# A wait after every fourth scatter: GpSimd lets four table writes land before it issues the next four

## The chip, the cores and the metric

The kernel runs on one core of a Trainium2 chip. The core has five engines, each with its own instruction stream: TensorE (PE, with its weight loads PEld), VectorE (DVE), ScalarE (ACT), GpSimd (POOL) and SyncE (SP), which here only issues DMAs. They order themselves by semaphores. The metric is the time of one execution on the device in microseconds, lower is better.

## The reference

One transformer layer with adaptive layer norm, on x of 8 batches x 1024 tokens x 512. Attention (16 heads, causal) comes first, then a mixture of 32 experts with 256 places each, beside a shared expert. Cut to what the change touches:

```python
x = x + ga * attention(layernorm(x) * (1 + ca) + sa)
h = layernorm(x) * (1 + cb) + sb
scores = sigmoid(h @ gate_w.T)                    # 32 experts in 8 groups of 4
topk_idx, topk_w = route_tokens(scores, bias_corr)  # 4 experts a token
pos = running count of tokens per expert, in token order
valid = pos < 256
xe[e, pos] = h[token]                             # gather into the experts' places
ye = relu2(xe @ up_w) @ down_w
routed = sum over the 4 choices of ye[e, pos] * topk_w * 2.5, where valid
shared = relu2(h @ shared_up_w.T) @ shared_down_w.T
x = x + gb * (routed + shared)
```

## The kernel before, in words

The program has four stages: the QKV projections, the attention, "projection and routing", and the experts. The change lies in the third, in `project_programs` (from line 1641).

That stage works on 16 units of 512 tokens (`UNITS`; 8 batches in two halves, so `u = 2 * b + half`), each of four tiles of 128 tokens (`UT`). For each unit PE multiplies the attention's result by the output matrix (`project`), and turns the normalised rows (`turn`, line 2213), which feed the gate's logits, the shared expert's up and down products (line 2194) and the counting of places (`places`). DVE adds the residual and normalises (`attend`; the small chain of variance and deviation ends in line 2028, which writes `ffn_h`), chooses experts (`choose`, six steps) and computes each choice's place (`give_slots`, line 2131, which releases `slot_done`). The order is software-pipelined by hand: in the program's body `u`, the engines finish unit `u` and prepare unit `u + 1`.

POOL's part of body `u` is a straight list, in this order: `modulate` for unit `u + 1` (lines 1876 and 1878: three of the four tiles, times one modulation row, plus another; each tile waits for DVE's normalised rows and PE's `turn` waits for it), `normalise` for unit `u + 2` (lines 1887 to 1892: the attention rows times the inverse totals, split into a high and a low part for PE's `project` in the next body), and `scatter` for unit `u` (line 1915). `normalise` is absent from the bodies 14 and 15, `modulate` from body 15.

A scatter is an indirect DMA: it writes 128 pairs (token number, weight), one from each partition, to the places of `slot_info` in DRAM that `slot` names. A unit has 16 of them, four tiles times four choices, issued one behind the other. Each adds 16 to `scattered[half]` when it has landed. SP waits on that semaphore in its body `u`, for the unit two before, and passes it on to DVE by `slot_free`, so that slot and info tiles (two of each, by half) are written again only when they have been read. In unit 14 (`UNITS - 2`) four of the scatters come ahead of the modulate for unit 15 and twelve after it (`SCATTERED_AHEAD`).

After unit 15's scatters have landed SP reads the whole table back (line 1852, `exp_info`), DVE turns it into indices, and POOL's gathers (line 384) open the experts' stage, in which POOL also issues the indirect DMAs that add the experts' rows to `out` (line 1489). Their order there is POOL's program order.

Of the kernel before, what the change touches and what calls it, by code (L numbers as in the profile page):

```python
# [23 lines left out]
UT = UNIT // P  # L24
HALVES = S // UNIT
NE, NGR, EPG = 32, 8, 4
TOPG, TOPK = 4, 4
# [9 lines left out]
def raw(ap):  # L37

    return ap.bitcast(FP32)
# [1601 lines left out]
def project_programs(nc, x, o_dram, inv_dram, mod_dram, woT, bo, gateT, bias, upT, downT, h2_dram, info_dram, out, late, bridge, relay, e_upT, e_downT):  # L1641
# [6 lines left out]
    with ExitStack() as ctx:  # L1648
# [59 lines left out]
        consts, pool_own, mark = late.consts, late.pool_own, late.mark  # L1708
# [9 lines left out]
        h2_out, x_out, scattered = late.h2_out, late.x_out, late.scattered  # L1718
        UNITS = NB * HALVES
# [2 lines left out]
        PT = UT - 1  # L1722
        TURNS = ((), (0,), (1, 2), ())
        SCATTERED_AHEAD = TOPK
        CHOSEN_AHEAD, PLACED_AHEAD = {0: (0, 1), 1: (2,), 2: (3,), 3: (4, 5)}, 4
        DOWN_AT = {0: 0, 1: 1, 3: 2, 4: 3}
        FIRST_CHOICE = {1: (1,), 5: (2,), 7: (3, 4, 5)}
# [2 lines left out]
        def steps(eng, body):  # L1730

            for half in range(HALVES):
                body(0, half, True)
            for b in range(1, LAST):
                for half in range(HALVES):
                    body(b, half, True)
            for half in range(HALVES):
                body(LAST, half, half + 1 < HALVES)
# [118 lines left out]
        def gpsimd(pool):  # L1857
            pool.wait_ge(bridge.pv_done, CREDIT + WEIGHED)
            pool.wait_ge(bridge.o_out[0], CREDIT + 16 * GROUPS)
            pool.memset(ones[:, :], 1.0).then_inc(pool_own, 1)  # L1860
            pool.memset(before[:, :], 1.0).then_inc(pool_own, 1)
            pool.wait_ge(pool_own, CREDIT + 2)

            pool.affine_select(out=before[:, :], in_=before[:, :], compare_op=ALU.is_gt, fill=0.0, base=0,
                               pattern=[[1, P]], channel_multiplier=-1).then_inc(pool_own, 1)

            pool.iota(earlier_i[:, :, :], pattern=[[1, NGR], [-1, NGR]], base=0, channel_multiplier=0)
            pool.iota(iota_i[:, :], pattern=[[1, NE]], base=0, channel_multiplier=0)
            pool.iota(tok_i[:, :], pattern=[[P, UT]], base=0, channel_multiplier=1).then_inc(pool_own, 1)

            def modulate(b, half):
                u = b * HALVES + half
                for t in range(PT):
                    pool.wait_ge(norm_done, CREDIT + UT * u + t + 1)
                    ht = h2[:, t, :]
                    pool.tensor_tensor(ht, ht, mod[:, 1, :], ALU.mult).then_inc(mul_done, 1)
                    pool.wait_ge(mul_done, CREDIT + PT * u + t + 1)
                    pool.tensor_tensor(ht, ht, mod[:, 2, :], ALU.add).then_inc(h_done, 1)

            def normalise(u):  # L1880

                pool.wait_ge(o_in, CREDIT + 16 * (1 + GH) * (u + 1))
                pool.sem_inc(mark, 1)
                for g in range(NG):
                    full = o_full[g % 2]
                    own = CREDIT + 3 * NG * (u - 1) + NG + 3 * g
                    pool.tensor_tensor(full[:, :], raw(o_lo[:, g, :]), raw(o_hi[:, g, :]), ALU.mult).then_inc(o_own, 1)
                    pool.wait_ge(o_own, own + 1)
                    pool.sem_inc(mark, 1)
                    pool.tensor_copy(o_hi[:, g, :], full[:, :]).then_inc(o_own, 1)  # L1890
                    pool.wait_ge(o_own, own + 2)
                    pool.tensor_tensor(o_lo[:, g, :], full[:, :], raw(o_hi[:, g, :]), ALU.subtract).then_inc(o_own, 1)

            normalise(1)
            relay.scope.give_credit(pool)

            def body(b, half, more):
                u = b * HALVES + half
                if u == UNITS - 2:
                    scatter(u, half, 0, SCATTERED_AHEAD)  # L1900
                if more:
                    modulate(*((b, 1) if half == 0 else (b + 1, 0)))
                if half == 0 and not (isinstance(b, int) and b == LAST) or half == 1 and more:
                    normalise(u + 2)
                scatter(u, half, SCATTERED_AHEAD if u == UNITS - 2 else 0, UT * TOPK)
                if not more:
                    pool.wait_ge(up_done, CREDIT + UP * UNITS)
                    pool.iota(relay.iota_i[:, :], pattern=[[1, NK]], base=0, channel_multiplier=0).then_inc(relay.iota_done, 1)

            def scatter(u, half, first, end):  # L1910

                pool.wait_ge(slot_done, CREDIT + u + 1)
                pool.sem_inc(mark, 1)
                for j in range(first, end):
                    pool.indirect_dma_start(  # L1915
                        info_dram[:, :], bass.IndirectOffsetOnAxis(slot[half][:, j:j + 1].bitcast(U32), 0),
                        info[half][:, j, :], None, bounds_check=SLOTS - 1, oob_is_err=False).then_inc(scattered[half], 16)

            steps(pool, body)
            pool.wait_ge(h2_out, CREDIT + 16 * UNITS)  # L1920
            for e in range(RELAY_RING):
                relay.gather(pool, e, e, h2_dram)
            experts.gpsimd(pool)
# [384 lines left out]
def build(nc, x, cT, wmod, wqkvT, bqk, bv, woT, bo, gateT, bias, sh_upT, sh_downT, e_upT, e_downT, out):  # L2308
    mod_dram = nc.dram_tensor("mod_rows", [NB + 1, 6, D], FP32, kind="Internal").ap()
    qk_dram = nc.dram_tensor("qk_parts", [4, NB * NG, P, S], FP32, kind="Internal").ap()  # L2310
    v_dram = nc.dram_tensor("v_rows", [NB * NG, S, P], FP32, kind="Internal").ap()
    o_dram = nc.dram_tensor("o_parts", [NB * NG, P, S], FP32, kind="Internal").ap()
    inv_dram = nc.dram_tensor("inverse_totals", [NB * NG, S // UNIT, GH, UNIT], FP32, kind="Internal").ap()
    h2_dram = nc.dram_tensor("h2_rows", [T + CAP, D], FP32, kind="Internal").ap()
    info_dram = nc.dram_tensor("slot_info", [SLOTS, 2], FP32, kind="Internal").ap()
    with ExitStack() as ctx:
        relay = Relay(nc, ctx)
        late = Late(nc, ctx)
        bridge = Bridge(nc, late, ctx)
        project = project_programs(nc, x, o_dram, inv_dram, mod_dram, woT, bo, gateT, bias, sh_upT, sh_downT, h2_dram, info_dram, out, late, bridge, relay, e_upT, e_downT)  # L2320
        bridge.place(nc, ctx)

        def attention_of(before):
            return attention_programs(nc, x, qk_dram, v_dram, o_dram, inv_dram, mod_dram, woT, bo, gateT, sh_upT, bridge, before)

        run_stages(nc, x, cT, wmod, wqkvT, bqk, bv, mod_dram, qk_dram, v_dram, h2_dram, info_dram, out, bridge, attention_of, project)
# [32 lines left out]
```

## Time and profile before

| | us |
|---|---|
| median of 3 timed runs | 2979.07 |
| lowest and highest of them | 2978.61, 2992.3 |
| the profiled execution | 2963.68 |
| its span, first to last instruction | 2961.9 |
| granted TensorE clock of the span, mean | 0.991 of 2.4 GHz |

| engine | busy us | share | instructions |
|---|---|---|---|
| PE | 2876.0 | 97% | 16480 |
| PEld | 2159.7 | 73% | 16480 |
| DVE | 2185.0 | 74% | 5344 |
| ACT | 1342.0 | 45% | 2436 |
| POOL | 1841.5 | 62% | 1077 |

Busy time is the time in which an instruction of that engine ran; instructions that only issue a DMA from SP, touch a register or a semaphore are not counted. POOL's indirect DMAs are counted, with the time in which POOL makes their descriptors, not with the time of the transfer. In the chain that ended last, followed back from the last instruction, the experts' adding DMAs have 6% of the span and the profile names unit 15's scatters ahead of them. "Idle before" and the engine behind the arrow say how long an engine stood still ahead of an instruction and what released it; "issue" is time in which it waited for nothing that the profile shows.

### The profile page before, as it was taken

To read this page: it belongs to the slowest core of one execution; us is meant where nothing else is said; L and a number is where in the kernel's file an instruction comes from. 1 tells how busy PE (TensorE), PEld (TensorE's weight loads), DVE (VectorE), ACT (ScalarE), POOL (GpSimd) and SP (SyncE) were. 2 spreads that over 40 slices of the span, in tenths; PEclk is the share of its full clock that TensorE was granted. 3 is DMA by queue.
4 is the path that set the end of the run, shared out by engine and by line. 5 is a ranking of instruction groups with operands and counts; after the bars stand their busy time and mean duration, and the time that the engine had idled before them with its cause. 6 is when DMAs were issued, how large, how long until landed. Compare 5 with 4: busy or idle time off the path is not lost. (4 is left out here: it accounts for less than half of the span.)

```text
span 2961.9 us, 49807 instructions
## 1 busy us (share of the span) xinstructions
PE 2876.0 (97%) x16480; PEld 2159.7 (73%) x16480; DVE 2185.0 (74%) x5344; ACT 1342.0 (45%) x2436; POOL 1841.5 (62%) x1077
## 2 busy tenths in 40 slices
PE   8999999999999999999999989999999999989996
PEld 5788888766666666666666578888888888878775
DVE  6555555678878878788787688888888888857764
ACT  2222222256666666666666533323332333237664
POOL 1333222268888887888878156667666766755664
PEclk9999999999999999999999999999999999999998
DMA  7555555755566556655566242233323322249996
GB/s 254 207 183 202 189 191 184 226 135 117 132 137 138 117 117 136 137 134 117 121 138 153 85 143 90 83 103 111 100 76 110 115 89 83 75 129 238 239 232 115
DMA packets 281948, 420.53 MB, mean 142 GB/s; under 512 B 48463, under 2 KB 132687, under 8 KB 281742
## 3 DMA queue, kind: packets, MB, share of 16 engines
q1 hardware_dynamic: 259214, 384.22, 45.8%
q0 software_dynamic: 22528, 33.72, 6.0%
q8 instruction: 109, 1.79, 0.3%
q14 instruction: 97, 0.79, 0.1%
HBM read 263.38 MB, written 153.01 MB: 141 GB/s over the span
## 5 line engine op out<-in xcount | busy, mean ns | idle before, releaser
L247 DVE CUSTOM_DVE_ANT_0 att_ps_s<-att_ps_s,att_causal 128x512 f32<-128x512 f32 (+1 forms) x992 | 469.5, 503 | 173.5 <-PE att_ps_s L1304 169.6
L1166 ACT ACTIVATE att_pt<-att_ps_p 128x512 f32<-128x512 f32 (+1 forms) x1024 | 524.2, 588 | 140.1 <-PE att_ps_p L1389 107.1
L1304 PE MATMUL att_ps_s<-att_ks,att_qs 96*128 96x512 f32 x1488 | 511.7, 371 | 2.2 <-DVE att_lower L253 0.6
L1386 PE MATMUL att_ps_p<-att_qs,att_ks 98*128 98x512 f32 (+3 forms) x1536 | 495.6, 363 | 8.5 <-ACT att_pt L1166 7.9
L1098 POOL TENSOR_TENSOR att_pt<-att_pt 128x1024 f32<-128x1024 f32 (+2 forms) x153 | 331.2, 2165 | 161.0 <-PE att_ps_o L1330 139.2
L1105 POOL TENSOR_TENSOR att_gathered<-att_gathered,att_pt 128x2048 f32<-128x2048 f32 (+1 forms) x92 | 388.1, 4219 | 7.2
L1915 POOL DMA_INDIRECT slot_info<-ffn_info,ffn_slot x256 | 278.8, 1089 | 110.3 <-issue 76.5
L253 DVE TENSOR_REDUCE att_lower<-att_ps_s 128x1 f32<-128x512 f32 x496 | 339.5, 684 | 5.2 <-PE att_ps_s L1304 5.2
L1386 PEld LDWEIGHTS att_ps_p<-att_qs,att_ks 98*128 98x128 f32 x1536 | 270.6, 190 | 81.0 <-issue 34.7
L1304 PEld LDWEIGHTS att_ps_s<-att_ks,att_qs 96*128 96x128 f32 x1488 | 273.4, 189 | 74.8 <-DVE att_rowmax L247 28.5
L577 POOL TENSOR_TENSOR qkv_x<-qkv_x,qkv_mod 128x512 f32<-128x512 f32 x60 | 83.5, 1392 | 368.3 <-DVE qkv_x L671 368.3
L1330 PE MATMUL att_ps_o<-att_pt,att_vs 128*32 128x512 f32 (+3 forms) x3072 | 267.6, 489 | 0.0
L2194 PE MATMUL ffn_ps_m<-ffn_dn_hi,ffn_a_hi 128*128 128x512 f32 x512 | 205.5, 401 | 3.2 <-DVE ffn_att L145 2.6
L1330 PEld LDWEIGHTS att_ps_o<-att_pt,att_vs 128*32 128x32 f32 x3072 | 90.1, 109 | 157.8 <-issue 117.0
L2194 PE MATMUL ffn_ps_m<-ffn_hT_hi,ffn_up_hi_first 128*128 128x512 f32 x512 | 201.8, 394 | 0.0
L840 PE MATMUL qkv_ps_m<-qkv_hT_hi,qkv_w_hi 128*128 128x512 f32 x512 | 200.0, 391 | 1.4 <-DVE qkv_hT_lo L676 1.4
L2194 PE MATMUL ffn_ps_m<-ffn_dn_hi,ffn_a_lo 128*128 128x512 f32 x512 | 200.2, 391 | 0.0
L2194 PE MATMUL ffn_ps_m<-ffn_dn_lo,ffn_a_hi 128*128 128x512 f32 x512 | 199.9, 390 | 0.0
L2194 PE MATMUL ffn_ps_m<-ffn_hT_lo,ffn_up_hi_first 128*128 128x512 f32 x512 | 199.7, 390 | 0.0
L2194 PE MATMUL ffn_ps_m<-ffn_hT_hi,ffn_up_lo_first 128*128 128x512 f32 x512 | 199.7, 390 | 0.0
L840 PE MATMUL qkv_ps_m<-qkv_hT_hi,qkv_w_lo 128*128 128x512 f32 x512 | 199.4, 389 | 0.0
L840 PE MATMUL qkv_ps_m<-qkv_hT_lo,qkv_w_hi 128*128 128x512 f32 x512 | 199.3, 389 | 0.0
(311 smaller groups left out, 6600.2 us busy)
## 6 DMA issues: line engine op xcount, KB each, us to landing
att_qs<-qk_parts SPq DMA_DIRECT2D x96, 512.0 KB, 6.8
att_ks<-qk_parts SPq DMA_DIRECT2D x96, 512.0 KB, 12.9
qk_parts<-qkv_out_hi SPq DMA_DIRECT2D x128, 256.0 KB, 2.2
qk_parts<-qkv_out_lo SPq DMA_DIRECT2D x128, 256.0 KB, 2.4
qkv_x<-x SPq DMA_DIRECT2D x16, 1024.0 KB, 5.5
v_rows<-qkv_out_v SPq DMA_DIRECT2D x64, 256.0 KB, 2.3
att_vs<-v_rows SPq DMA_DIRECT2D x32, 512.0 KB, 16.1
o_parts<-att_o SPq DMA_DIRECT2D x64, 256.0 KB, 7.6
```

The costliest lines, as they stand in the source:

```text
L247: dve.tensor_tensor_reduce(part, part, self.causal[:, UNIT - (c1 - c0):UNIT], scale=1.0, scalar=MASKED, op0=ALU.add, op1=ALU.max, accum_ou ...
L253: dve.reduce_max(under[:, low:low + 1], part, axis=AX.X).then_inc(self.max_done, 1)
L577: pool.tensor_tensor(xt, xt, mod[:, 1, :], ALU.mult).then_inc(mul_done, 1)
L840: last = pe.matmul(ps_m[n % BANKS][:, :], w_part[:, k, (n % NG) * P:(n % NG + 1) * P], h_part[:, k, :], start=k == 0 and a + c == 0, stop= ...
L1098: pool.tensor_tensor(into, into, tile(c)[:, :, col:UNIT], ALU.add).then_inc(add_done, 1)
L1105: pool.tensor_tensor(into, into, tile(c)[:, :, col:UNIT], ALU.add).then_inc(add_done, 1)
L1166: act.activation(tile(c)[:, h, col:UNIT], ps_p[(NPROB * prev.g + n) % NP][:, col:UNIT], ACT.Exp, scale=float(HD) ** -0.5).then_inc(exp_don ...
L1304: pe.matmul(bank("s", cur.g, i)[:, 0:c1 - c0], qs[cur.slot][0:STACK, h, t * P:(t + 1) * P], ks[cur.slot][0:STACK, h, c0:c1], start=True, s ...
L1330: last = pe.matmul(ps_o[h * HD:(h + 1) * HD, col:UNIT], vs[group.slot][:, kt, h * HD:(h + 1) * HD], tile(c)[:, h, col:UNIT], start=kt == 0 ...
L1386: last = pe.matmul(part[:, i * (UNIT - col):(i + 1) * (UNIT - col)], ks[prev.slot][:, h + i, kt * P:(kt + 1) * P], qs[prev.slot][:, h + i, ...
L1915: pool.indirect_dma_start(info_dram[:, :], bass.IndirectOffsetOnAxis(slot[half][:, j:j + 1].bitcast(U32), 0), info[half][:, j, :], None, b ...
L2194: last = pe.matmul(bank, a[m], c[n], start=i + j == 0, stop=i + 1 == len(pairs) and j == 2)
```

## The change

In `scatter`, for all units but the last, POOL waits ahead of the scatters 4, 8 and 12 until all scatters before it in that unit (and in the earlier units of the same half) have landed. The `sem_inc` on `mark` gives the wait an instruction of its own to stand on, as elsewhere in this program. That makes three waits in each of the units 0 to 14. The scatters themselves, their order and their semaphore stay as they were.

```diff
         SCATTERED_AHEAD = TOPK
+        AT_ONCE = 4
...
                 pool.wait_ge(slot_done, CREDIT + u + 1)
                 pool.sem_inc(mark, 1)
                 for j in range(first, end):
+                    if u < UNITS - 1 and j and j % AT_ONCE == 0:
+                        pool.wait_ge(scattered[half], 16 * (UT * TOPK * (u // HALVES) + j))
+                        pool.sem_inc(mark, 1)
                     pool.indirect_dma_start(
                         info_dram[:, :], bass.IndirectOffsetOnAxis(slot[half][:, j:j + 1].bitcast(U32), 0),
                         info[half][:, j, :], None, bounds_check=SLOTS - 1, oob_is_err=False).then_inc(scattered[half], 16)
```

## Rows read from the trace of the kernel before

**Rows 1.** the page, part 1: busy time, share of the span, instructions of each engine.
```profile
PE 2876.0 (97%) x16480; PEld 2159.7 (73%) x16480; DVE 2185.0 (74%) x5344; ACT 1342.0 (45%) x2436; POOL 1841.5 (62%) x1077
```

**Rows 2.** what PE waited for, 1760 to 2660: us in total, times, longest.
```profile
PE ffn_ps_t L2213 <- DVE ffn_hT_lo L1996: 1.2, 1, 1.2
PE ffn_ps_t L2213 <- POOL ffn_h L1878: 0.9, 1, 0.9
...
PE ffn_ps_m L2194 <- ACT ffn_relu L1968: 0.7, 1, 0.7
```

**Rows 3.** stretches: length, busy us of PE, PEld, DVE, ACT, POOL, clock, DMA share, GB/s.
```profile
1760.00:2624.00 864.00, 861.87 (x4110) 699.69 (x4109) 706.93 (x1502) 284.52 (x500) 585.09 (x494) 1.00 0.32 99
2552.00:2571.00 19.00, 19.00 (x97) 15.62 (x96) 15.91 (x48) 10.59 (x18) 14.11 (x14) 1.00 0.02 2
2600.00:2624.00 24.00, 24.00 (x120) 18.86 (x119) 16.39 (x56) 11.77 (x21) 7.42 (x8) 1.00 0.70 220
2660.00:2961.00 301.00, 265.95 (x1592) 223.02 (x1590) 193.57 (x344) 191.98 (x315) 172.32 (x122) 0.95 0.86 208
```

**Rows 4.** POOL in order of time, one of 13 repeating units: start, duration, idle before.
```profile
2488.84 1.03 POOL L1915 DMA_INDIRECT slot_info<-ffn_info,ffn_slot  x1 [1.21 <-DVE ffn_slot L2131]
...
2509.88 0.97 POOL L1915 DMA_INDIRECT slot_info<-ffn_info,ffn_slot  x1 [0.30 <-issue]
2522.54 1.52 POOL L1876 TENSOR_TENSOR ffn_h<-ffn_h,ffn_mod 128x512 f32<-128x512 f32 x1 [11.69 <-DVE ffn_h L2028]
2524.14 1.35 POOL L1878 TENSOR_TENSOR ffn_h<-ffn_h,ffn_mod 128x512 f32<-128x512 f32 x1
```

**Rows 5.** what POOL waited for, 1740 to 2660.
```profile
POOL ffn_h L1876 <- DVE ffn_h L2028: 188.3, 15, 31.6
```

**Rows 6.** POOL from the last scatter of unit 13 to those of unit 15.
```profile
2569.11 0.97 POOL L1915 DMA_INDIRECT slot_info<-ffn_info,ffn_slot  x1 [0.30 <-issue]
2571.51 1.37 POOL L1915 DMA_INDIRECT slot_info<-ffn_info,ffn_slot  x1 [1.43 <-DVE ffn_slot L2131]
...
2577.29 1.14 POOL L1915 DMA_INDIRECT slot_info<-ffn_info,ffn_slot  x1 [0.30 <-issue]
2584.63 1.51 POOL L1876 TENSOR_TENSOR ffn_h<-ffn_h,ffn_mod 128x512 f32<-128x512 f32 x1 [6.20 <-DVE ffn_h L2028]
...
2624.79 0.97 POOL L1915 DMA_INDIRECT slot_info<-ffn_info,ffn_slot  x1 [15.24 <-DVE ffn_slot L2131]
...
2646.66 0.97 POOL L1915 DMA_INDIRECT slot_info<-ffn_info,ffn_slot  x1 [0.30 <-issue]
```

**Rows 7.** POOL: the shortest idle before a repeating modulate.
```profile
2226.44 1.53 POOL L1876 TENSOR_TENSOR ffn_h<-ffn_h,ffn_mod 128x512 f32<-128x512 f32 x1 [10.38 <-DVE ffn_h L2028]
```

**Rows 8.** PE's first turn of a repeating unit.
```profile
2527.27 0.60 PE L2213 MATMUL ffn_ps_t<-all_ident,ffn_h 128*128 128x128 f32 x4
```

**Rows 9.** DVE: unit 14's slots given, and small TENSOR_SCALARs beside scatters and alone.
```profile
2563.27 0.43 DVE L2104 TENSOR_SCALAR ffn_den<-ffn_den 128x4 f32<-128x4 f32 x1
...
2570.48 0.18 DVE L2131 SCALAR_TENSOR_TENSOR ffn_slot<-ffn_place,ffn_over 128x16 int32<-128x16 f32 x1
...
2582.19 0.17 DVE L280 TENSOR_SCALAR ffn_mv<-ffn_tmp 128x4 f32<-128x4 f32 x1
...
2619.83 0.17 DVE L2104 TENSOR_SCALAR ffn_den<-ffn_den 128x4 f32<-128x4 f32 x1
```

**Rows 10.** SP's read of the table after the last scatter.
```profile
2648.84 0.35 SPq L1852 DMA_DIRECT2D exp_info<-slot_info  x1
```

**Rows 11.** landing of the 64 gathers (min, median, max).
```profile
DMA to landing us min/median/max: 3.4/4.8/8.4
```

**Rows 12.** DMA issues: the adding scatters of the experts, us to landing.
```profile
out<-exp_y,exp_tok_add POOLq DMA_INDIRECT x64, 5.6
```

**Rows 13.** PE's first turn of the last unit.
```profile
2587.61 0.66 PE L2213 MATMUL ffn_ps_t<-all_ident,ffn_h 128*128 128x128 f32 x4 [0.95 <-POOL ffn_h L1878]
```

**Rows 14.** what PE waited for after 2655.
```profile
PE exp_ps_t L1596 <- DMA exp_xg<-h_rows,exp_tok_get: 14.5, 7, 4.5
```

## The prediction

> **What bounds the kernel now.** I read the shares by engine first, then what TensorE (PE) waited for in the stage that the diff touches, then GpSimd (POOL) there in order of time. PE is busy 97% of the span, VectorE (DVE) 74%, POOL 62% [rows 1]. In the projection and routing stage PE is the bound outright: of the 864 us from 1760 to 2624 it is busy 861.87, at a granted clock of 1.00, and its three waits sum to 2.8 us [rows 2, 3]. So POOL's time costs something there only where it makes PE wait, and no change of POOL's work before 2624 can win more than 2.8 us.
>
> In a repeating unit POOL modulates, splits the attention rows, then issues 16 scatters, from 2488.84 to 2509.88 + 0.97 = 2510.85 in the unit shown, each 0.30 us behind the one before. Then it idles 11.69 us, because the next modulate waits for DVE's normalised rows [rows 4]. Over the stage that wait is 188.3 us in 15 [rows 5]. Without the first (31.6) and the last (6.20, [rows 6]) it is 150.5 us in 13, mean 11.6; the shortest of the 13 is 10.38 [rows 7]. Behind the modulate there is a second slack: POOL finishes its first tile at 2524.14 + 1.35 = 2525.49, and PE turns that tile at 2527.27, 1.78 us later, without having waited [rows 4, 8]. A repeating unit therefore takes about 11.69 + 1.78 = 13.5 us more on POOL before PE notices.
>
> **The change, part by part.** It adds 45 waits, at scatters 4, 8 and 12 of units 0 to 14. Nothing is removed, no transfer is added, and no instruction moves to another queue. Each wait turns the gap of 0.30 us into W = (landing of the fourth scatter, from the end of its instruction) + (POOL's restart), and so delays what is queued behind it on POOL by D = 3 x (W - 0.30) a unit. Queued behind are the remaining scatters, then the modulate of the unit after next, then the split of attention rows and the next scatters. Who waits for these: PE for the modulate, SP for its store; DVE asks for a unit's landing only two units later.
>
> Restart: unit 14's slots are written at 2570.48 + 0.18 = 2570.66 and POOL, idle and waiting on that, issues at 2571.51, so 0.85 us [rows 6, 9]. Landing: the trace lists none for these scatters. The nearest row is the very last one, which ends at 2646.66 + 0.97 = 2647.63; SP, which waits for it to land, issues its read at 2648.84 [rows 6, 10], so the landing is at most 1.21 us from the end of the instruction. I take 1.21: W = 2.06, D = 3 x 1.76 = 5.3 us. That row had a nearly empty DMA beside it, and the waits of units 0 to 13 have the same: DMA share 0.02 from 2552 to 2571 in unit 13 [rows 3].
>
> Bounds of W: below, 0.30, if the four have landed before POOL could issue again; then D = 0. It could not pay below nothing, since the gap is already there and PE has only 2.8 us to give back. Above, the gathers of 256 KB, median 4.8 us from issue to landing in a stage with DMA share 0.86 [rows 3, 11]: less one instruction of 0.97 and with the restart W = 4.8 - 0.97 + 0.85 = 4.68, D = 13.1. Farther still, the adding scatters of 256 KB, 5.6 us [rows 12]: W = 5.48, D = 15.5. A scatter here moves 128 rows of 8 bytes; the row of its own kind is the nearest.
>
> The Trainium skill, page "DMA: Bandwidth & Descriptors", section "Anatomy of one DMA — SWDGE (gpsimd) path", puts the fixed cost of such a DMA near 2.0 us, most of it the receipt of the write, heaviest for HBM. The row's 1.21 us from the end of the instruction is 2.18 from its start, so the two agree if that cost counts from the start; counted from the end, an estimate by that page is W = 2.85, D = 7.7, and the sum below would be about +0.8 us in place of +0.5.
>
> Units 0 to 12: 5.3 us lie inside the idle 10.4 to 11.7. Cost 0. If that cover were gone, each us beyond D = 13.5 (12.2 in the unit with 10.38) would stop PE one for one.
>
> Units 13 and 14, the tight place: no rows are split there, unit 14's first four scatters stand between unit 13's 16 and the last modulate, and that modulate is one that PE already waits for, 0.95 us [rows 13]. Unit 13's scatters end at 2569.11 + 0.97 = 2570.08; unit 14's first could follow at 2570.38 but starts at 2571.51 for want of slots, which gives 1.13; its four end at 2577.29 + 1.14 = 2578.43, and POOL idles 6.20 before the modulate at 2584.63 [rows 6]. Slack 1.13 + 6.20 = 7.33 against D = 5.3: covered, with 2.0 us to spare. The four now end at 2578.43 + 5.3 - 1.13 = 2582.6, which laps over two small TENSOR_SCALARs of the chain that feeds the modulate (0.17 at 2582.19, and its neighbour, [rows 9]). Such an operation took 0.43 beside scatters and 0.17 with POOL idle [rows 9]; twice 0.26 is 0.5 us, on PE's path: **+0.5 us**. The Trainium skill (page "SBUF — State Buffer", section "Who interferes with whom") says that a DVE operation in a two-port mode and a GpSimd one exclude each other for the whole instruction; by that one of the two could wait up to a whole scatter, 0.97 us, and the term would be about +1.0. The rows bear the lock out, at less than a whole instruction.
>
> Unit 14: scatters 4 to 15 come after the modulate. The wait at 4 is for scatters issued before the modulate, so free. Those at 8 and 12 run beside SP's store and the experts' weights, DMA share 0.70 [rows 3], and could be slow. The last unit's scatters, which open the chain that sets the end, come after 15.24 us of idling for slots [rows 6]. With 8.4 us, the slowest gather [rows 11], for both: 2 x (8.4 - 0.97 + 0.85 - 0.30) = 14.0 < 15.24 - 0.85 = 14.4. Cost 0. Unit 15 has no waits, so the chain from its scatters to the experts keeps its length.
>
> Sum: +0.5 us on the profiled execution's 2963.68, 2964.2. The median of the timed runs is 2979.07, 15.4 above that execution for the same program, so I carry the difference over: **2979.6 us**.
>
> **Rivals.**
> (A) Only the tight place gives way. W between 2.73 and 4.68, for instance when the landing is that of the gathers. At D = 13.1 the last modulate is 13.1 - 7.33 = 5.8 us late, and the unit with 10.38 us adds 0.9: +6.7 us, 2986. For it: no row shows a landing of these scatters in mid-stage. Against: 1.21 us in the one row, and a DMA share of 0.02.
> (B) Slower: the landing becomes the bound of every unit. It decides from D = 13.5 a unit (W = 4.8); what lies beyond stops PE in all 14. At W = 5.48: 12 x 2.0 + 3.3 + 8.2 = +35.5 us, 3015. For it: 5.6 us is what a DMA from POOL took elsewhere [rows 12]; against: that one carries 256 KB, reads its target and has a busy DMA.
> (C) Faster: the waits move nothing in the stage, but the experts' stage starts in another phase and loses its waits for gathers, 14.5 us in 7 [rows 14], along with the 2.8: at most -17.3, 2962. Against: unit 15's scatters start on slots, whose time barely moves.
> (D) The waits never bind (W = 0.30): 2979.1, the same to any measurement.
>
> **How the numbers follow.** Forecast with D 0.84, A 0.07, B 0.06, C 0.03. I call 0.5% (15 us) what a measurement can tell from no change. Forecast, D and A lie inside it; of B, most is beyond; of C, a corner. Allowing for a timing that strays (the runs before span 13.7 us): faster 0.04, same 0.88, slower 0.08. Range 2974 to 2990: below, 2.8 us of PE waits and some of C; above, A with 2986 and a little of B.
>
> **What would show it.** Right: gaps of about 2 us before scatters 4, 8 and 12; POOL's idle before the repeating modulates down from 11.7 to 6 or 7; PE's waits to 2624 still near 3 us; unit 15's first scatter still released by slots. Wrong: a modulate released by POOL itself, PE waiting for POOL in the repeating units, or a gap over 4.8 us.

## The result, and the profile after

Changed kernel: median 2963.82 us of 8 runs (2954.59 to 2973.01); before: 2979.49 of 8 (2976.67 to 2992.33). Ratio 0.9931, 95% interval 0.9907 to 0.9955: faster by some 15 us, where 2979.6 was forecast. A repeat gave 0.9949 [0.9933, 0.9965].

The profiled execution of after says the opposite at first sight: 2973.01 us, against 2963.68 in the one shown of before. Why is the subject of this section and the next. First the rows that answer to those of before. Page, part 1 [rows 1], then what PE waited for from 1772 to 2672 (the last scatter starts at 2658.05), against [rows 2]:

```profile
PE 2884.4 (97%) x16480; PEld 2164.5 (73%) x16480; DVE 2179.5 (73%) x5344; ACT 1341.4 (45%) x2436; POOL 1835.6 (62%) x1077
```

```profile
...
PE ffn_ps_t L2217 <- DVE ffn_hT_lo L2000: 1.2, 1, 1.2
...
PE ffn_ps_m L2198 <- ACT ffn_relu L1972: 0.7, 1, 0.7
PE ffn_ps_t L2217 <- POOL ffn_h L1879: 0.6, 1, 0.6
```

Stretches of after, the stage (as [rows 3]) and the experts, columns as there:

```profile
1772.00:2636.00 864.00, 862.19 (x4112) 699.94 (x4111) 700.53 (x1502) 284.47 (x500) 578.18 (x494) 1.00 0.32 99
2672.00:2970.00 298.00, 262.94 (x1588) 219.06 (x1586) 192.38 (x340) 191.33 (x315) 173.97 (x121) 0.96 0.88 210
```

POOL in a repeating unit of after, in order of time (as [rows 4]), and its waits from 1752 to 2672 (as [rows 5]):

```profile
2500.56 1.03 POOL L1919 DMA_INDIRECT slot_info<-ffn_info,ffn_slot  x1 [1.22 <-DVE ffn_slot L2135]
...
2508.03 0.96 POOL L1919 DMA_INDIRECT slot_info<-ffn_info,ffn_slot  x1 [2.01 <-DMA slot_info<-ffn_info,ffn_slot]
...
2526.26 0.97 POOL L1919 DMA_INDIRECT slot_info<-ffn_info,ffn_slot  x1 [0.30 <-issue]
2534.20 1.51 POOL L1877 TENSOR_TENSOR ffn_h<-ffn_h,ffn_mod 128x512 f32<-128x512 f32 x1 [6.97 <-DVE ffn_h L2032]
```

```profile
POOL ffn_h L1877 <- DVE ffn_h L2032: 123.7, 15, 32.7
POOL slot_info L1919 <- DMA slot_info<-ffn_info,ffn_slot: 96.6, 44, 6.6
```

POOL at the tight place (as [rows 6]) and PE's first turn of the last unit (as [rows 13]):

```profile
2596.01 1.52 POOL L1877 TENSOR_TENSOR ffn_h<-ffn_h,ffn_mod 128x512 f32<-128x512 f32 x1 [2.69 <-DVE ffn_h L2032]
...
2613.56 0.97 POOL L1919 DMA_INDIRECT slot_info<-ffn_info,ffn_slot  x1 [2.84 <-DMA slot_info<-ffn_info,ffn_slot]
2624.92 0.97 POOL L1919 DMA_INDIRECT slot_info<-ffn_info,ffn_slot  x1 [6.56 <-DMA slot_info<-ffn_info,ffn_slot]
2636.17 0.97 POOL L1919 DMA_INDIRECT slot_info<-ffn_info,ffn_slot  x1 [5.62 <-DVE ffn_slot L2135]
```

```profile
2598.99 0.65 PE L2217 MATMUL ffn_ps_t<-all_ident,ffn_h 128*128 128x128 f32 x4 [0.62 <-POOL ffn_h L1879]
```

All of that came out as the prediction's steps have it: the wait costs a gap of 2.01 us, it eats POOL's idle (11.69 to 6.97), and PE is as busy as before. So against the execution shown of before nothing is won. From the start of the first scatter to that of the last, which is called the stage from here on, that execution takes 2646.66 - 1778.20 = 868.5 us, after takes 867.9.

What is different is the kernel before in its other executions. Profiled twice more, it took 882.4 and 887.8 us from the first scatter to the last. PE's waits of the repeat labelled again_before, 1760 to 2672, and two stretches of 600 us, again_before and then after_third_look (columns as in [rows 3]):

```profile
...
PE ffn_ps_t L2213 <- DVE ffn_hT_lo L1996: 4.7, 8, 1.2
PE ffn_ps_m L2194 <- issue: 2.6, 4, 1.2
PE ffn_ps_m L2194 <- ACT ffn_relu L1968: 2.3, 1, 2.3
PE ffn_ps_t L2213 <- POOL ffn_h L1878: 1.8, 1, 1.8
```

```profile
1900.00:2500.00 600.00, 594.18 (x2808) 480.49 (x2807) 484.51 (x1013) 192.22 (x338) 400.11 (x338) 0.99 0.31 96
```

```profile
1900.00:2500.00 600.00, 600.00 (x2856) 487.84 (x2855) 488.68 (x1037) 198.58 (x350) 404.77 (x345) 1.00 0.32 99
```

Where it starts is seen on DVE in again_before. DVE evicts the second projected tile (L145) 0.76 us late, put down to "remote". PE's last matmul of that tile, below it, ended at 1976.86 + 0.39 = 1977.25; DVE starts at 1978.80:

```profile
1977.34 0.69 DVE L151 BATCH_NORM_STATS2 ffn_stats<-ffn_x 128x6 f32<-128x512 f32 x1
1978.80 0.69 DVE L145 TENSOR_TENSOR ffn_att<-ffn_ps_m,ffn_bo 128x512 f32<-128x512 f32 x1 [0.76 <-remote]
```

```profile
1976.86 0.39 PE L2194 MATMUL ffn_ps_m<-ffn_wo_hi,ffn_o_lo 128*128 128x512 f32 x1
```

An engine reports a finished tile by raising a semaphore by one, called a count here. The trace holds the time at which counts of PE were raised. This one came at 1978.78, 1.53 us after the recorded end of its matmul; in after, and in the first profile of before, a count comes 0.01 us after. The next tile's count came at 1979.98, only 1.20 us later, where a tile takes 2.72 us: so the count was late and not the work. POOL was issuing its sixteen scatters throughout, the last from 1976.53 to 1977.51. Late eviction, late normalisation, late modulate, late turn: that unit takes 59.85 us, from its first up tile to the next unit's, instead of 59.23.

In unit 8, beside the scatters of unit 7, it is worse. ACT in again_before waits for PE's up tiles, the products with the shared expert's first matrix; below it PE's last matmul of the tile that ACT takes at 2219.62, issued on time, and one issued with a gap; then stretches around it:

```profile
2208.22 0.60 ACT L1968 ACTIVATE ffn_relu<-ffn_ps_m 128x512 f32<-128x512 f32 x1 [3.54 <-remote]
...
2216.03 0.60 ACT L1968 ACTIVATE ffn_relu<-ffn_ps_m 128x512 f32<-128x512 f32 x1 [6.17 <-remote]
...
2219.62 0.60 ACT L1968 ACTIVATE ffn_relu<-ffn_ps_m 128x512 f32<-128x512 f32 x1 [1.96 <-remote]
```

```profile
2210.78 0.39 PE L2194 MATMUL ffn_ps_m<-ffn_hT_hi,ffn_up_lo_first 128*128 128x512 f32 x1
...
2216.01 0.48 PE L2194 MATMUL ffn_ps_m<-ffn_wo_hi,ffn_o_hi 128*128 128x512 f32 x1 [0.33 <-issue]
```

```profile
2212.00:2216.00 4.00, 3.42 (x15) 2.36 (x14) 0.00 (x0) 0.00 (x0) 3.08 (x4) 1.00 0.02 0
2216.00:2220.00 4.00, 1.99 (x6) 1.31 (x7) 0.77 (x2) 2.01 (x4) 1.29 (x2) 0.75 0.01 0
2220.00:2224.00 4.00, 4.00 (x11) 3.14 (x10) 2.68 (x4) 3.17 (x5) 0.00 (x0) 0.50 0.00 0
```

The tile whose last matmul ended at 2210.78 + 0.39 = 2211.17 was counted at 2219.60, 8.4 us late, and ACT took it at 2219.62; the two ahead of it were 7.6 and 2.5 us late. PE, whose next tiles need the banks that ACT empties, stopped, and its clock fell to the lower level (0.50, 1.2 GHz, in 2220 to 2224). That unit took 67.0 us.

The sum for again_before against the 868.0 us of after_third_look: six units at 59.85 for 59.23, 3.7; the stall, 67.0 - 59.2 = 7.8; the last two units, 63.3 - 62.1 = 1.2 and 41.5 - 39.8 = 1.7. Together 14.4 us, and 882.4 - 868.0 = 14.4. The medians differ by 14 to 16.

That the profiles of after are long as a whole has another place. From 604 to 632 us, in the attention, the clock was low: 0.70 in after and 1.00 in the profile shown of before, but 0.82 in before_third_look too:

```profile
604.00:632.00 28.00, 27.12 (x121) 20.78 (x119) 19.36 (x59) 11.60 (x22) 8.12 (x3) 0.70 0.68 162
```

```profile
604.00:632.00 28.00, 27.67 (x147) 20.96 (x151) 23.83 (x78) 16.75 (x32) 12.92 (x5) 0.82 0.67 152
```

The first scatter came 2 to 14 us later in profiles with that stretch than in those without (1781.7 to 1790.2 against 1776.6 to 1779.9). It lies ahead of the change. All three profiles of after have it, one of the three of before, and of the other nine paced_to_unit_13 alone; so it is not bound to the waits, but whether after has it more often is open, as is what sets it off.

### The profile page after: what moved, and what is told of

Read it like the earlier page. It is cut to its first block, busy times and chain, and to the rows that moved or that the text cites. A ratio compares the mean times of both kernels' runs of the same rounds, so it can differ in the third digit from the quotient of the medians.

```text
span 2971.3 us, 49852 instructions
## 1 busy us (share of the span) xinstructions
PE 2884.4 (97%) x16480; PEld 2164.5 (73%) x16480; DVE 2179.5 (73%) x5344; ACT 1341.4 (45%) x2436; POOL 1835.6 (62%) x1077
## 4 chain that ended last, share of the span: by engine, by line
PE 75%; POOL 7%; DMA 5%; issue 5%; DVE 4%; ACT 3%; DVEq 0%; POOLq 0%; SPq 0%; ACTq 0%
PE ffn_ps_m L2198 26%; PE qkv_ps_m L840 12%; PE att_ps_s L1304 7%; PE att_ps_p L1386 7%; PE att_ps_o L1330 7%; PE qkv_ps_m L844 6%; DMA out<-exp_y,exp_tok_add 4%; POOL att_gathered L1105 3%; POOL att_pt L1098 2%; PE att_ps_s L1361 2%; PE att_ps_p L1389 2%; ACT att_pt L1166 1%; PE ffn_ps_t L2217 1%; PE exp_ps_u L1607 1%; PE qkv_ps_t L796 1%
## 5 line engine op out<-in xcount | busy, mean ns | idle before, releaser
L1919 POOL DMA_INDIRECT slot_info<-ffn_info,ffn_slot x256 | 271.5, 1061 | 182.3 <-DMA slot_info<-ffn_info,ffn_slot 96.6
L577 POOL TENSOR_TENSOR qkv_x<-qkv_x,qkv_mod 128x512 f32<-128x512 f32 x60 | 83.4, 1390 | 371.8 <-DVE qkv_x L671 371.8
```

Of the source, the lines that this page charges most:

```text
L1919: pool.indirect_dma_start(info_dram[:, :], bass.IndirectOffsetOnAxis(slot[half][:, j:j + 1].bitcast(U32), 0), info[half][:, j, :], None, b ...
```

## The experiments

One table for all. "Stage" is from the start of the first scatter to that of the last, in the one profiled execution. "Late" are PE's counts of up and projected tiles raised over 0.12 us after the last recorded end of such a tile (a lower bound where two are late together), of all recorded in the stage; some records are missing.

| kernel | ratio [95%] | stage, us | late counts |
|---|---|---|---|
| before, as shown | | 868.5 | 0 of 174 |
| again_before | 1.0007 [0.9987, 1.0027] | 882.4 | 27 of 146 |
| before_third_look | one run | 887.8 | 27 of 145 |
| inc_only | 1.0000 [0.9974, 1.0026] | 884.8 | 32 of 146 |
| waits_in_unit_7 | 0.9970 [0.9958, 0.9981] | 882.7 | 25 of 149 |
| waits_every_8 | 0.9956 [0.9935, 0.9976] | 871.9 | 8 of 135 |
| after | 0.9931 [0.9907, 0.9955] | 867.9 | 1 of 154 |
| again_after | 0.9949 [0.9933, 0.9965] | 868.2 | 0 of 153 |
| after_third_look | one run | 868.0 | 1 of 157 |
| waits_every_2 | 1.0242 [1.0208, 1.0275] | 951.9 | 0 of 169 |
| pause_and_wait | 1.0061 [1.0041, 1.0080] | 901.8 | 1 of 148 |
| pause_only | 1.0013 [1.0000, 1.0025] | 887.9 | 0 of 160 |
| paced_by_tiles | 0.9975 [0.9960, 0.9990] | 880.4 | 3 of 143 |
| paced_to_unit_13 | 0.9943 [0.9923, 0.9963] | 869.7 | 4 of 144 |
| four_scatters_alone | one run | 867.9 | 0 of 171 |

**The changed kernel again, and the kernel before again** (no edit).

> The changed kernel once more, beside the kernel before. Theory 1 (the waits are hidden; the 0.7% by which the timed runs differ is made in stages ahead of the change and comes from which executions were compared): ratio to before within 0.997 to 1.003 when both take turns on one chip, and from the first scatter of unit 0 to the last of unit 15 867.8 to 868.6 us as in both profiles. Theory 2 (the waits really win 0.7%): ratio 0.990 to 0.996 again, with a stage that gets shorter by more than 10 us in some profile. Theory 3 (45 more instructions on GpSimd shift its code or its phase, and that wins): 0.990 to 0.996 too, but the stage stays at 868 us and another stage is shorter.

> The kernel before against itself, which shows how far two sets of runs of one program lie apart. All theories: ratio 1.000. Theory 1 adds that its runs spread over 15 us or more, with the spread in the stages ahead of the change (the projections and the attention), at a granted clock that moves between 0.989 and 0.994.

Medians 2965.29 and 2981.04 us. The gain is real, and "it was the executions compared" falls. The spread of before is not all ahead of the change either, as theory 1 has it: the stage of again_before alone is 14 us longer than that of the profile shown. This profile gave the late counts above.

**The added increments without the waits.**

```diff
                     if u < UNITS - 1 and j and j % AT_ONCE == 0:
-                        pool.wait_ge(scattered[half], 16 * (UT * TOPK * (u // HALVES) + j))
                         pool.sem_inc(mark, 1)
```

> The 45 added semaphore increments without the waits: the same instructions on GpSimd to within the wait, and scatters that follow each other after 0.30 us as before. Theory 1: 1.000 (0.997 to 1.003). Theory 2: 1.000, since nothing is spaced. Theory 3 (code or phase): 0.990 to 0.996, as with the change.

1.0000, with 32 late counts: the gain is not from moved code.

**A wait ahead of every second scatter.**

```diff
-        AT_ONCE = 4
+        AT_ONCE = 2
```

> A wait after every second scatter: 7 waits a unit in place of 3. The gap at a wait was 2.0 us in the changed kernel's profile, 1.7 more than without. Theory 1: 7 x 1.7 = 11.9 us a unit, inside the 11.7 + 1.78 of units 0 to 12, but 4.6 beyond the 7.33 of the tight place between units 13 and 14: +5 us, ratio 1.000 to 1.004. Theory 2 (the waits win by spacing the scatters): at least as much as with three waits, 0.993 or less. Theory 3: near 0.993, since there are more added instructions still.

Slower by 2.4%, more than was expected. POOL's and PE's waits from 1760 to 2740:

```profile
POOL slot_info L1919 <- DMA slot_info<-ffn_info,ffn_slot: 316.9, 104, 8.0
```

```profile
PE ffn_ps_t L2217 <- POOL ffn_h L1879: 59.2, 14, 8.4
```

No count of an up or projected tile is late, but now POOL is the bound of every unit (the rival B of the prediction). Seven waits reach into the time at which SP's transfers run (DMA share 0.94 from 2262 to 2268), where one gap was 6.32 us in place of 2.0. In the unit whose scatters start at 2232.06 the seven gaps sum to 20.9 us, 18.8 more than before, which is 5.3 over the slack of 13.5, and PE waits for the modulate:

```profile
2267.59 1.28 POOL L1919 DMA_INDIRECT slot_info<-ffn_info,ffn_slot  x1 [6.32 <-DMA slot_info<-ffn_info,ffn_slot]
```

The stage is 83.4 us longer than that of before; PE's waits on POOL are 59.2 of it, and 51 us of the stage ran at the lower clock (0.50), which the stage of before as shown never did.

**Waits in unit 7 alone.**

```diff
-                    if u < UNITS - 1 and j and j % AT_ONCE == 0:
+                    if u == 7 and j and j % AT_ONCE == 0:
```

> Only unit 7 keeps its three waits (j = 4, 8, 12); all other units issue their sixteen scatters as before. Three theories of what the change won (some 15 us of the timed median). Late counts: in the repeated run of the kernel before, unit 7 showed PE's count of finished tiles reaching ACT 2.5, 4.8 and 8.4 us after the tile's recorded end while POOL issued its sixteen scatters without a pause, and units 1 to 6 had a period of 59.85 us for 59.24; each is cured where the waits stand. Then this kernel wins the stall of unit 7 alone: about 7 us of 2980, ratio 0.9977 (2973 us), its profile has no idle over 1.2 us of ACT ahead of ffn_relu in unit 7, and the first to the last scatter takes 874 to 878 us. Carried on: one stall shifts all that follows; then it wins all of it, ratio 0.995. Everywhere: unit 7 is chance and the gain is a little in each unit; then ratio 0.999 to 1.000.

0.9970, some 9 us: the ratio is near the first theory's 0.9977, but the stage is not, 882.7 us for 874 to 878. (4.8 in its text is 7.6 as counted above: two counts were late together.) In its one profile unit 8 has no stall, but unit 1 has one of 7.3 us, and units 4 to 7, 12 and 13 run at 59.8 to 59.9; units 8 to 11, behind the waits, run at 59.2. Late counts that cost time thus stay away for some units once something has cleared them, and come back. A stall clears them as well as the waits do: units 2 and 3 here, and units 9 to 13 of again_before and before_third_look, run at 59.2 behind one with unbroken runs. The longest stall has a usual place: in again_before, before_third_look and inc_only it lies beside unit 7's scatters (67.0, 67.0 and 67.5 us for that unit). There the gap behind the first scatter is 2.21 us in every profile with sixteen scatters a unit, also in those without a stall.

**One wait a unit.** AT_ONCE = 8.

> AT_ONCE = 8: one wait for landing a unit, in the middle of the run of sixteen, for units 0 to 14. If what counts is that the run of sixteen is broken at all: the whole gain, ratio 0.994 to 0.996, stage (first to last scatter) about 868 us. If what counts is how many scatters stand out at once, eight are twice the change's four and half of before's sixteen: about half the gain, 0.997 to 0.998. If the change's waits win nothing and the gain is from something else: 1.000.

0.9956: nearly all of the gain by its median and its stage, though the interval (to 0.9976) reaches into the 0.997 to 0.998 of the second theory. Eight late counts are left, the largest 1.5 us, and two units at 59.75 and 60.3.

**Pauses in place of the waits for landing.**

```diff
-                        pool.wait_ge(scattered[half], 16 * (UT * TOPK * (u // HALVES) + j))
+                        pool.tensor_tensor(o_full[0][:, :], o_full[1][:, :], o_full[1][:, :], ALU.mult).then_inc(pool_own, 1)
+                        pool.wait_ge(pool_own, CREDIT + 4 + 3 * u + j // AT_ONCE)
```

pause_only has 340 columns of the spare tile multiplied by themselves, and no wait for the result ahead of the next scatter; one stands ahead of the next `normalise`, which writes the same tile.

> In place of each wait for landing GpSimd runs one TENSOR_TENSOR of 128x512 on a spare tile (about 1.3 us) and waits for its own count, so that the four scatters before it have been issued, not landed, before the next is handed out. GpSimd's program can't run ahead of its work, and the pace is about that of the change (3 x 1.6 us more a unit, inside 11.7 us of idle). If the pace or the running ahead is what hurt: the whole gain, ratio 0.994 to 0.996. If the landing of the scatters is what counts (writes standing out): little, 0.998 to 1.000. The VectorE could be held a little by the added operation: at most 3 x 0.6 us a unit, off the path.

> In place of each wait for landing GpSimd runs one TENSOR_TENSOR of 128x340 on a spare tile (about 0.9 us), and nothing waits for it (the first two waits that stand ahead of it are for work long done). The pace is slowed by 3 x 0.9 us a unit and GpSimd's program may run ahead of its work as before. If the pace alone counts: most of the gain, 0.995 to 0.997. If the running ahead or the landing counts: 0.999 to 1.001. With the run before it: both win = pace; only the one with the wait wins = running ahead; neither wins = landing.

Neither wins, which by their own text speaks for the landing. The profiles say otherwise: no late counts either, but 60.5 and 61.5 us a unit. Groups of POOL by line, PE's waits and the sums of a stretch in pause_only, 1900 to 2500:

```profile
L1922 POOL TENSOR_TENSOR ffn_o_full<-ffn_o_full 128x340 f32<-128x340 f32 x30 | 25.4, 846 | 0.3
```

```profile
PE ffn_ps_t L2221 <- DVE ffn_hT_lo L2004: 10.4, 10, 1.2
```

```profile
1900.00:2500.00 600.00, 589.55 (x2797) 477.11 (x2796) 503.88 (x1011) 191.96 (x337) 427.76 (x366) 1.00 0.31 95
```

DVE is busy 503.88 us in 600 / 60.5 = 9.92 units, 50.8 each; in after_third_look 488.68 in 10.13, 48.2. The added 3 x 0.846 = 2.5 us on POOL cost DVE 2.6, and PE waits 1.0 of it a unit. It is seen on single operations: one of DVE on 128x4, which takes 0.16 to 0.17 us in the four units where no added operation runs beside it, ends here at 2282.05 + 1.15 = 2283.20, just behind POOL's at 2283.18:

```profile
2282.05 1.15 DVE L2117 TENSOR_SCALAR ffn_den<-ffn_den 128x4 f32<-128x4 f32 x1
```

```profile
2282.39 0.79 POOL L1922 TENSOR_TENSOR ffn_o_full<-ffn_o_full 128x340 f32<-128x340 f32 x1
```

(The Trainium skill, "SBUF — State Buffer", "Who interferes with whom", has a GpSimd operation shut out a DVE one of a two-port mode for its whole length; the length agrees here, 2.6 us for 2.5, but the trace does not tell an operation's mode.) These two runs are confounded by their own cost, so a pause that costs nothing had to be found.

**Paced by PE's counts.**

```diff
-                    if u < UNITS - 1 and j and j % AT_ONCE == 0:
-                        pool.wait_ge(scattered[half], 16 * (UT * TOPK * (u // HALVES) + j))
+                    if u < UNITS - 1 and j in (4, 8):
+                        pool.wait_ge(up_done, CREDIT + UP * (u + 1) + {4: 5, 8: 8}[j])
+                        pool.sem_inc(mark, 1)
+                    if u < UNITS - 3 and j == 12:
+                        pool.wait_ge(proj_done, CREDIT + UT * (u + 2) + 3)
                         pool.sem_inc(mark, 1)
```

> No wait for landing and no added operation: ahead of the 5th scatter GpSimd waits for PE's count of tile 4 of the next unit, ahead of the 9th for tile 7, ahead of the 13th for the third projected tile (this one in units 0 to 12 alone), which breaks the run of sixteen at about the times at which the change breaks it. The theory now: in a long unbroken run of scatters PE's count of a finished tile reaches VectorE and ScalarE late (1.5 us in units 1 to 6, 2.5 to 8.4 us in unit 7 of the repeated run of the kernel before), and any break cures that. Then this wins what the change wins: ratio 0.994 to 0.997, no late count, 59.2 us a unit, and at most 3 us of it are given back in units 13 to 15, where GpSimd is late. Rival: the scatters must have landed; then the late counts stay and the ratio is 0.999 to 1.001. (The run with one operation as a pause had no late count but 60.5 us a unit, as VectorE lost 1.2 us a unit to the added operation; by that the rival has the smaller chance.)

59.23 us in every repeating unit, and no late count until unit 13's scatters. The time is short of the theory: 0.9975. "At most 3 us given back" was wrong, by a fault of the edit. In unit 14 POOL now waits for tiles of unit 15:

```profile
2619.87 1.01 POOL L1922 DMA_INDIRECT slot_info<-ffn_info,ffn_slot  x1 [24.85 <-PE ffn_ps_m L2201]
...
2628.51 0.98 POOL L1922 DMA_INDIRECT slot_info<-ffn_info,ffn_slot  x1 [3.82 <-PE ffn_ps_m L2201]
```

The last scatter came 52.4 us after unit 15's first tile, for 39.8 in after. So the same without the two:

```diff
-                    if u < UNITS - 1 and j in (4, 8):
+                    if u < UNITS - 2 and j in (4, 8):
```

> As paced_by_tiles, without the two waits in unit 14: there they waited for tiles of unit 15 (24.85 and 3.82 us), and the last scatter came 52.4 us after unit 15's first tile in place of 39.8. That took 12.6 us of what the even units had won. Theory (a break is enough, landing is not needed): ratio 0.994 to 0.996, 59.2 us a unit, 40 to 42 us from unit 15's first tile to the last scatter. Rival (landing is needed for the time): ratio 0.9975 or more, as with the two waits.

0.9943, stage 869.7 us, the whole gain, and no wait for landing anywhere: the wait for landing as such is not needed, any break of this length will do. Whether the scatters have to have landed is not settled for the time, as the breaks here are 2.1 to 4.5 us long and a landing takes an estimated 1.2 (2.01 - 0.85 of restart). For the late counts pause_only speaks against it: there most of the second and third breaks of a unit are 0.96 us, and none is late. The four late counts are all beside the unbroken runs that are left in units 13 and 14. One rival is untested: each break also moves the later scatters against PE's tiles, and no run moves an unbroken run of sixteen as a whole.

**Fewer scatters.**

```diff
-                for j in range(first, end):
+                for j in range(first, end if u == UNITS - 1 else 4):
```

(and the two waits of SP on these counts, to match)

> The kernel before with only the first four scatters of each of units 0 to 14 (the other twelve are left out, so the experts get fewer tokens; units' other work is unchanged). If it is the run of sixteen that makes PE's counts late: none late by over 0.2 us, 59.2 us a unit, and no less than that, since PE is busy throughout: the stage then shows that the change's 59.2 us is all that scatters can give back. If late counts have another cause: periods of 59.85 us and a stall of 5 to 8 us somewhere, as in the repeated run of the kernel before. Its whole time is not compared, as the experts' stage has other work.

No late count, 59.23 us a unit, stage 867.9. With twelve of the sixteen gone the stage is no shorter than after's 868.0, so the waits of four have given back all that the other twelve scatters cost PE here. PE is busy 862.39 of 864 us there:

```profile
1760.00:2624.00 864.00, 862.39 (x4112) 700.18 (x4111) 691.84 (x1502) 284.78 (x501) 385.46 (x315) 1.00 0.31 99
```

**A third look at each.**

> The kernel before once more, for its profile alone: of three profiles of its scatters (two of this kernel, one with added increments only) two had late counts, with 59.85 us a unit and a stall of 7 us, and one had none. Theory: this one has them too (chance two in three), and its stage from first to last scatter is then 878 to 886 us against 868.5.

> The changed kernel once more, for its profile alone: theory: no late count, 59.2 us a unit, 868 us from first to last scatter, as in both its profiles so far. Open: both had 14 to 17 us of the lower clock near 610 us, in the attention, and 8 to 12 us more ahead of the first scatter than any profile without the waits of four. If that belongs to the kernel it is here again, if it is chance it is likely gone.

Both much as expected: 887.8 us is a little over the range (it has a stall of 3.8 us in unit 1 besides), and after_third_look has one late count, of 0.63 us. The open question came out for "it is here again": the lower clock near 610 lasts 10.2 us, and the first scatter came at 1781.7. One profile in three of the kernel before is free of late counts, and none of the two other kernels with an unbroken run in most units. Such executions look rarer than that: of the 103 other executions of the kernel before on record the shortest took 2969.75 us, 6 us more than the profile shown. PE's waits of before_third_look, 1760 to 2680, then of after_third_look, 1760 to 2660:

```profile
PE ffn_ps_t L2213 <- POOL ffn_h L1878: 9.1, 4, 3.3
PE ffn_ps_t L2213 <- DVE ffn_hT_lo L1996: 6.0, 9, 1.2
PE ffn_ps_m L2194 <- issue: 3.0, 3, 1.5
PE ffn_ps_m L2194 <- ACT ffn_relu L1968: 2.3, 1, 2.3
```

```profile
PE ffn_ps_t L2217 <- DVE ffn_hT_lo L2000: 1.2, 1, 1.2
PE ffn_ps_m L2198 <- ACT ffn_relu L1972: 0.7, 1, 0.7
PE ffn_ps_t L2217 <- POOL ffn_h L1879: 0.6, 1, 0.6
```

## Why the prediction was wrong

Wrong: 2979.6 us with 0.04 for faster, against 2963.8.

- **The step that failed** is the first: "no change of POOL's work before 2624 can win more than 2.8 us". It is true of the execution it was read from [rows 2, 3] and not of the kernel. In again_before the same view sums to 11.4 us of PE's waits, a slower clock after the stall, and more idle than these name: 14.4 us of stage in all.
- **The sign of it was in the sum**: the median lay 15.4 us above the profiled execution, and I carried the difference over to the changed kernel as if it belonged to something else. In the other two profiles of before the stage is longer by about as much, 14 and 19 us. With the waits that is gone, so nothing was there to carry.
- W: 2.06 forecast, 1.96 to 2.02 measured in nearly every wait of the repeating units, 2.01 in the row shown. D: 3 x 1.71 = 5.1 for 5.3. The idle before the repeating modulates: 6.97 in the unit shown, "6 or 7". The page of the Trainium skill weighed there ("DMA: Bandwidth & Descriptors", "Anatomy of one DMA — SWDGE (gpsimd) path") has 2.0 us a DMA; 2.01 - 0.85 of restart + 0.96 of the scatter is 2.1 from its start: the trace agrees with the count from the start.
- The tight place: 2.69 us of idle left, forecast 2.0. The +0.5 us on two small operations did not show: PE's turn there waited 0.62, before 0.95.
- Unit 14's last two waits: 2.84 and 6.56, together 8.8 us beyond the usual 0.30 each where 14.0 were allowed, and 5.62 us of idle were left ahead of unit 15. Cost 0, as forecast.
- Rival C, the only one for faster, named the wrong place: from the last scatter to the end after takes 313.2 us, before 315.3, within the 312.0 to 315.3 of the profiles of either kernel. A (the tight place) and B (the landing as the bound) did not occur; POOL became the bound of every unit with waits at every second scatter.

What is not settled: why counts of PE are held up beside a long run of scatters, when in again_before none of the recorded ones of ACT's or DVE's in the stage is over 0.02 us late; and what tips an execution into it. In units with late counts the first scatter came 3.9 us after the first up tile and in free ones 3.7, which may be cause or effect. The profile shown of before is odd in another way: it is the only one that has every count of ACT and DVE in the stage, 1210 of 1210, where again_before has 1044 of 1209 and after 1086 of 1209. Whether the recording has a part in the late counts no run tells. Nor can the trace tell a late count from a late receipt of the tile's last write: the Trainium skill, "Perfetto Trace Analysis", "Tensor Engine Instruction (MATMUL, LD_WEIGHTS)", says that a matmul's reported end is an estimate and that its count is pushed only once PSUM has acknowledged the write. No run here tells these apart.

## What to carry to other kernels

A bound read from one profiled execution holds for that execution: where its time lies well under the timed median, profile the kernel again before you say what can't be won. A long unbroken run of small GpSimd scatters can go along with other engines being late though it holds none of them by data, so break it where GpSimd has idle time, by whatever wait costs nothing; and count that idle first, since a wait for landing after every second scatter cost 2.4%. A pause made of added GpSimd work is no free pause: 2.5 us of it a unit cost DVE 2.6.

## What the runs showed of the hardware that was not expected

- In a run of sixteen scatters of 128 rows of 8 bytes, 1.28 us apart, counts of PE's up and projected tiles were raised 0.2 to 8.4 us late; with breaks of 0.96 us or more after each four, at most 0.7.
- The effect has two levels from execution to execution and from unit to unit: 59.23 or 59.85 us a unit, with a stall of 4 to 8 us now and then, for one and the same program.
- The gap at a wait for the landing of such a scatter was 2.0 us beside a nearly idle DMA, of which the landing is an estimated 1.2 (2.01 - 0.85 of restart), and 6.3 us beside SP's transfers (DMA share 0.94).
